# Expert blocks made in twos in a vision tower on eight cores of a Trainium2 chip

## The chip, the cores and the metric

The kernel runs on the 8 cores of one Trainium2 chip (two dies, cores 0 to 3 and 4 to 7). Each core works on 8 of the 64 images with all the weights, and the cores exchange nothing. The metric is the device time of the slowest core in microseconds (us), median of several runs. In the texts TensorE is the engine of the matmuls (PE in the rows, PEld its weight loads), VectorE is DVE, ScalarE is ACT, GpSimd is POOL, and SyncE, which here only issues DMAs, is SP.

## What is computed

Images of 96 x 96 become 36 patches and a class token each (S = 37, D = 192). Then follow attention with 12 heads of 64, a feed-forward part with quantized weights and inputs, attention with an erf weighting, attention with a softmax, and a mixture of experts, all with residual sums. The change lies in the last part, which in the reference is this (E = 8 experts, K = 2, FF = 768):

```python
logits = xf @ Wrouter
topk_w, topk_idx = jax.lax.top_k(logits, K)
topk_w = jax.nn.softmax(topk_w.astype(jnp.float32), axis=-1).astype(x.dtype)
we = jnp.zeros((N, E), x.dtype).at[jnp.arange(N)[:, None], topk_idx].add(topk_w)

def body(acc, expert):
    W1e, W2e, we_e = expert
    h = jax.nn.gelu(xf @ W1e, approximate=False)
    return (acc + we_e[:, None] * (h @ W2e), None)
out, _ = jax.lax.scan(body, jnp.zeros_like(xf), (W1, W2, we.T))
```

Every expert is computed for every token and weighted with its share `we`, which is zero for all but two experts.

## The kernel before

A core has N = 296 tokens, in T = 4 tiles of R = 74 tokens (two images each). They stand on the columns here: features on the partitions, tokens on the free axis. 32-bit products are split: a rounded high part (`F32R`, one pass through TensorE) and a rounded rest, the low part; a product is the sum of high by high, high by low and low by high.

**The inputs of the experts**, `xT`, have three planes of 128 x 296 (line 135). Plane 1 is the high part of features 0 to 127, plane 0 their low part. Of the 64 features left, plane 2 has the high part on rows 0 to 63 and the low part on rows 64 to 127. The layer norm writes those 64 features twice into `y`, so that their transpose stands on both halves of the rows. Per tile, `high_columns` (line 1043, ACT, one cast of 128 x 148 out of PSUM, line 1045) writes planes 1 and 2, and VectorE then subtracts for the low parts (lines 1349 and 1351). The router's matmuls (line 756, five per tile) read the same planes.

**The weights of an expert** come by two DMAs into one of two `est` buffers. ACT casts the high parts in four pieces (`expert_high`, lines 985 and 988), GpSimd subtracts for the low parts (`expert_low`, lines 447, 452, 453). `e1h` and `e1l` are high and low part of the first weight, 128 x 2 x 768; of the last 64 features both halves of the rows hold the same weights. Four slots hold experts.

**The stream of blocks.** Each expert's hidden layer is cut into FM = 6 blocks of 128 rows, 48 blocks in all. For block j:

- `up(j)` (line 770): five matmuls of 128 x 128 by 128 x 296 into PSUM bank j % 4 (line 782). `products` (line 745) lists them: low x by high w, high x by high w, high x by low w for features 0 to 127, then plane 2 by the high and by the low weights of the last 64 features, on 128 rows each.
- `gelu(j)` on ACT (line 1073) reads the bank into `graw` (a ring of 10). `gate(j)` on DVE (line 1418) multiplies by the shares of the expert, which `shares(e)` (line 798) has spread over 128 rows with two matmuls on 8 rows (line 808). `high(j)` on ACT (line 1079) rounds into `gh`, and `low(j)` on DVE (line 1425) writes the rest into `gl`; both are rings of 3.
- `down(j)` (line 785): five matmuls (lines 791, 792, 793, 795, 796) that add to banks 4 and 5 over all 48 blocks.

TensorE's order is written out in the loop at line 827: up(j) and down(j - 8) in turn (LAG = 8), the turning of the shares (line 823) after up(5), shares(0) after up(7), and shares(e + 1) ahead of every sixth down (before downs 3, 9, 15, ...). ACT's loop goes gelu(j), high(j - 6), and one piece of `expert_high` for the expert after next at four of six blocks. DVE goes gate(j + 1), low(j). Ahead of the stream stand the last transposes (line 514), the router (line 756) and the residual's transposes (line 817).

```python
            for j in range(E * FM + LAG):
                if j < E * FM:
                    up(j)
                if j == LAG - 3:
                    shares_turned()
                if j == LAG - 1:
                    shares(0)
                if j >= LAG and (j - LAG) % FM == 3 and (j - LAG) // FM + 1 < E:
                    shares((j - LAG) // FM + 1)
                if j >= LAG:
                    down(j - LAG)
```

The first attention (lines 562 to 577) has matmuls on 64 rows already: the scores of two heads, one on the upper and one on the lower 64 rows, taken in turn.

Of the kernel before, what the change touches and what calls it, by code (L numbers as in the profile page):

```python
# [6 lines left out]
F32R = mybir.dt.float32r  # L7
# [12 lines left out]
R = IPT * S  # L20
T = BC // IPT
N = T * R
# [3 lines left out]
K1 = D - K0  # L26
# [3 lines left out]
E, FF = 8, 768  # L30
FM = FF // 128
# [72 lines left out]
def build_program(nc, t):  # L104
    ctx = ExitStack()
    with ctx:
# [3 lines left out]
        def signals(stage, names):  # L110
            return {n: sem(f"{stage}_{n}") for n in names.split()}


        def put(where, name, shape, dt):
            size = 2 if dt == BF16 else 4
            for d in shape[1:]:
                size *= d
            got = nc.alloc_sbuf_tensor_at(name, shape, dt, offset=where[0])
            where[0] += (size + 31) // 32 * 32
            assert where[0] <= 229344, (name, where[0])  # L120
            return got


        ps = ctx.enter_context(nc.psum_tensor("ps", [128, 8, 512], F32))
# [3 lines left out]
        fix = [16512]  # L128
# [3 lines left out]

        xf = put(fix, "xf", [128, 2, N], F32)

        xT = put(fix, "xT", [128, 3, N], F32R)
        ident = put(fix, "ident", [128, 128], F32)
        identb = put(fix, "identb", [128, 128], BF16)
        posb = put(fix, "posb", [R, D], F32)
# [147 lines left out]
        def after(L, name, i):  # L286

            if name in ("tr", "xt"):
                return COLS[i // 2][name], 2 * TURNED.index(L) + i % 2 + 1
            return LN[i][name], L + 1  # L290
# [6 lines left out]
        X = signals("experts", "web up gelu gate gh gl down lowB out")  # L297
# [8 lines left out]
        def cols(i):  # L306
            return slice(i * R, (i + 1) * R)
# [190 lines left out]
        def _(pe):  # L498

            for c in range(NK // 2):  # L500
                pe.wait_ge(IN[f"x{c}"], 32)
                for i in range(T):
                    for k in (2 * c, 2 * c + 1):
                        mm = nc.tensor.matmul(ps[0:R, 2 * i, 0:D], xp[:, k, cols(i)], wtok[:, k, :],  # L504
                                              start=(k == 0), stop=(k == NK - 1))
# [241 lines left out]
            def products(hi, lo, a, b):  # L747
                return ((1, hi[:, 0, a:b]), (0, hi[:, 0, a:b]), (1, lo[:, 0, a:b]), (2, hi[:, 1, a:b]), (2, lo[:, 1, a:b]))
# [18 lines left out]
                     "turn6": of_layer(turn_rows, L6), "logits": router_logits})  # L767


            def up(j):  # L770
                e, m = divmod(j, FM)
                e1h, e1l, _ = slots[e % SLOTS]
                if m == 0:
                    pe.wait_ge(W["el"], 4 * e + 4)
                if j == 0:

                    pe.wait_ge(RT["raw"], 2)
                    residual_turned()
                if j >= 4:
                    pe.wait_ge(X["gelu"], j - 3)  # L780
                for n, (k, wt) in enumerate(products(e1h, e1l, 128 * m, 128 * m + 128)):
                    mm = nc.tensor.matmul(ps[:, j % 4, 0:N], wt, xT[:, k, :], start=(n == 0), stop=(n == 4))  # L782
                mm.then_inc(X["up"], 1)

            def down(j):
                e, k = divmod(j, FM)
                w2 = slots[e % SLOTS][2]
                first, last = j == 0, j == E * FM - 1
                pe.wait_ge(X["gl"], j + 1)
                high, low = gh[:, j % 3, :], gl[:, j % 3, :]  # L790
                nc.tensor.matmul(ps[:, 4, 0:N], w2[:, k, 0:K0], high, start=first, stop=False)  # L791
                nc.tensor.matmul(ps[:, 4, 0:N], w2[:, k, D + K1:2 * D], high, start=False, stop=False)  # L792
                nc.tensor.matmul(ps[:, 4, 0:N], w2[:, k, 0:K0], low, start=False, stop=last)  # L793

                nc.tensor.matmul(ps[:, 5, 0:N], w2[:, k, K0:D + K1], high, start=first, stop=False)  # L795
                mm = nc.tensor.matmul(ps[:, 5, 0:N], w2[:, k, K0:D + K1], low, start=False, stop=last)  # L796
                mm.then_inc(X["down"], 1)

            def shares(e):

                if e == 0:
                    pe.wait_ge(RT["weTl"], 1)
                    pe.wait_ge(RT["select"], 1)
                    pe.wait_ge(RT["resB"], 1)
                else:
                    pe.wait_ge(X["gate"], max(FM * (e - 1), 1))
                for part in range(2):
                    mm = nc.tensor.matmul(ps[:, 6 + e % 2, 0:N], select[:, e, :], weT[:, part, :],  # L808
                                          start=(part == 0), stop=(part == 1))
                mm.then_inc(X["web"], 1)  # L810

            def residual_turned():

                pe.wait_ge(RT["hx"], T)
                for c, (a, b) in enumerate(((0, K0), (K0, D))):
                    for i in range(T):
                        tr = nc.tensor.transpose(ps[0:b - a, 4 + 2 * c, cols(i)], hx[:, i, a:b], ident[0:R, 0:R])
                    tr.then_inc(RT["hxt"], 1)

            def shares_turned():  # L820
                pe.wait_ge(RT["we"], 1)
                for i in range(T):
                    tr = nc.tensor.transpose(ps[0:E, 7, cols(i)], we[:, i, :], ident[0:R, 0:R])
                tr.then_inc(RT["weT"], 1)


            for j in range(E * FM + LAG):
                if j < E * FM:
                    up(j)
                if j == LAG - 3:  # L830
                    shares_turned()
                if j == LAG - 1:
# [6 lines that stand above are left out]
        @block.scalar  # L839
        def _(act):  # L840
# [132 lines left out]
            def expert_high(e, c):  # L973
                e1h, _, e2 = slots[e % SLOTS]
                if c == 0:
                    act.wait_ge(e_in[e % 2], 32 * (e // 2) + 32)
                    if e == 0:
                        act.wait_ge(Q["ready"], 2)
                    elif e == 1:
                        act.wait_ge(F["res"], T)  # L980
                    elif e >= SLOTS:
                        act.wait_ge(X["down"], FM * (e - SLOTS + 1))
                raw1, raw2 = est[e % 2]
                if c < 2:
                    nc.scalar.copy(e1h[:, c, :], raw1[:, c * FF:(c + 1) * FF]).then_inc(W["eh"], 1)  # L985
                else:
                    k = slice((c - 2) * FM // 2, (c - 1) * FM // 2)
                    nc.scalar.copy(e2[:, k, 0:D], raw2[:, :].rearrange("p (k n) -> p k n", k=FM)[:, k, :]
                                   ).then_inc(W["eh"], 1)
# [52 lines left out]

            def high_columns(i):
                act.wait_ge(*after(L6, "tr", i))
                nc.scalar.copy(xT[:, 1:3, cols(i)], ps[:, 2 * i, 0:2 * R].rearrange("p (c r) -> p c r", c=2)
                               ).then_inc(COLS[i // 2]["xt"], 1)

            def logits_out(i):
                act.wait_ge(RT["logits"], i + 1)
                if i == 0:  # L1050
# [13 lines left out]
                     "scores2": at_scores2,  # L1064
                     "exp2": of_layer(exponentials, A2, prob1, float(HE) ** -0.5), "turn2_out": turned_out2,
                     "oturn2_out": of_layer(outputs_out, A2), "scores1": router_ready, "high6": high_columns, "logits_out": logits_out})


# [23 lines left out]
            for j in range(E * FM + LAG - 2):  # L1092
                e, m = divmod(j, FM)
# [12 lines left out]
        def _(dve):  # L1106
# [53 lines left out]
            def masks_in(_):  # L1160
                dve.wait_ge(IN["masks"], 16)
                nc.vector.tensor_copy(query_rows[:, :, :], mask_in[:, 0:2 * R].rearrange("p (a r) -> p a r", a=2)
                                      ).then_inc(C["masks"], 1)
                nc.vector.tensor_copy(key_cols[:, :], mask_in[:, 2 * R:2 * R + HR]).then_inc(C["masks"], 1)
                dve.wait_ge(IN["ident"], 16)
                nc.vector.tensor_copy(identb[:, :], ident[:, :]).then_inc(C["identb"], 1)
# [387 lines left out]
```

## Time and profile before

| | us |
|---|---|
| median of 3 runs | 262.26 (262.02 to 262.76) |
| the profiled execution | 262.23 |
| its span, slowest of 8 cores (cores 0 and 6) | 260.4 |
| spans of the cores | 256.8 to 260.4 |
| TensorE busy in the span | 223.9 (86%) |
| VectorE busy | 155.1 (60%) |
| ScalarE busy | 125.9 (48%) |
| GpSimd busy | 114.3 (44%) |

The span goes from a core's first to its last instruction; the profiled execution took 1.8 us more than it. Matmuls overlap: one of 0.30 us may begin 0.14 us after the one before, so the distance of starts tells the pace, and the duration the way through the array. A first matmul whose weight load was not hidden begins, in the rows, with that load. PEclk is the granted clock in tenths of 2.4 GHz.

### The profile page before, as it was taken

What the parts mean: (1) busy time and instruction counts of PE and PEld (TensorE: products, weight loads), DVE (VectorE), ACT (ScalarE), POOL (GpSimd) and SP (SyncE); (2) the same over time, 40 slices, a digit from 0 to 9 for tenths busy, and PEclk for the clock granted to TensorE, in tenths of its full rate; (3) what the DMA queues carried; (4) which work ended last, traced back from release to release, by engine and by line L of the source; (5) the groups of instructions that cost most, each with busy time, mean ns of one, the idle gap of its engine ahead of it and who ended that gap; (6) DMA issues with size and microseconds to landing.
All of it is one profiled execution on the core that took longest, in us unless ns stands there. A gap on an engine that the chain in (4) does not pass through costs nothing.

```text
span 260.4 us, 4548 instructions; the slowest of 8 cores (256.8 to 260.4 us)
## 1 busy us (share of the span) xinstructions
PE 223.9 (86%) x1690; PEld 197.6 (76%) x1690; DVE 155.1 (60%) x369; ACT 125.9 (48%) x279; POOL 114.3 (44%) x157
## 2 busy tenths in 40 slices
PE   0967899899984669898889999949979999999994
PEld 0847758659961368696778999938979999999993
DVE  0043160129888845753964381596277899997574
ACT  1001137457159541913024992105766887685551
POOL 4175008050278621490540063161696888983000
PEclk9997799999999559999679995575879999999999
DMA  6999599500000000005000004100034442400001
GB/s 141 213 240 309 112 264 279 225 1 3 4 3 0 0 0 3 1 0 213 1 0 3 0 3 173 41 1 0 3 102 148 176 178 86 161 1 1 3 0 35
DMA packets 6677, 20.35 MB, mean 78 GB/s; under 512 B 1320, under 2 KB 3048, under 8 KB 6336
## 3 DMA queue, kind: packets, MB, share of 16 engines
q1 hardware_dynamic: 5840, 18.64, 22.8%
q0 software_dynamic: 384, 0.84, 2.0%
q10 hardware_dynamic: 432, 0.59, 0.9%
q8 instruction: 13, 0.21, 0.4%
q14 instruction: 8, 0.07, 0.1%
HBM read 19.84 MB, written 0.23 MB: 77 GB/s over the span
## 4 chain that ended last, share of the span: by engine, by line
PE 72%; DVE 11%; DMA 7%; ACT 3%; SPq 2%; issue 2%; POOL 1%; DVEq 0%; ACTq 0%; POOLq 0%
PE ps L782 13%; DMA w<-in_w_dram 7%; PE ps L524 6%; PE ps L680 6%; PE ps L525 5%; PE ps L791 3%; PE ps L528 3%; PE ps L529 3%; PE ps L796 3%; PE ps L792 3%; PE ps L795 3%; PE ps L793 3%; PE ps L612 3%; PE ps L741 2%; PE ps L717 2%; PE ps L600 2%
## 5 line engine op out<-in xcount | busy, mean ns | idle before, releaser
L1425 DVE TENSOR_TENSOR gl<-graw,gh 128x296 fp32r<-128x296 f32 x48 | 39.4, 821 | 9.6 <-ACT gh L1079 8.6
L447 POOL TENSOR_TENSOR e1l<-est,e1h 128x768 fp32r<-128x768 f32 x16 | 30.2, 1907 | 24.0 <-ACT e1h L985 23.9
L782 PE MATMUL ps<-xT,e1h 128*128 128x296 f32 x144 | 36.5, 318 | 0.0
L524 PE MATMUL ps<-xf,w 128*128 128x148 f32 x108 | 26.2, 328 | 4.2 <-DMA w<-in_w_dram 2.0
L1073 ACT ACTIVATE graw<-ps 128x296 f32<-128x296 f32 x48 | 20.1, 419 | 18.8 <-PE ps L782 18.7
L782 PE MATMUL ps<-xT,e1l 128*128 128x296 f32 x96 | 28.9, 311 | 0.0
L782 PEld LDWEIGHTS ps<-xT,e1h 128*128 128x128 f32 x144 | 26.7, 205 | 0.2 <-issue 0.2
L525 PE MATMUL ps<-xf,w 128*128 128x148 f32 x108 | 25.6, 324 | 0.0
L524 PEld LDWEIGHTS ps<-xf,w 128*128 128x128 f32 x108 | 20.0, 221 | 5.2 <-ACT xf L846 2.6
L379 POOL TENSOR_TENSOR vare<-mv,eps_ln 74x1 f32<-74x1 f32 x24 | 5.5, 229 | 40.6 <-DVE mv L1115 40.3
L1418 DVE TENSOR_TENSOR graw<-graw,ps 128x296 f32<-128x296 f32 x48 | 21.6, 452 | 2.7 <-PE ps L808 2.7
L1079 ACT CAST gh<-graw 128x296 fp32r<-128x296 f32 x48 | 20.9, 435 | 3.0 <-DVE graw L1418 2.1
L525 PEld LDWEIGHTS ps<-xf,w 128*128 128x128 f32 x108 | 20.0, 220 | 0.0
L782 PEld LDWEIGHTS ps<-xT,e1l 128*128 128x128 f32 x96 | 19.5, 203 | 0.0
L1172 DVE TENSOR_REDUCE peak<-ps 74x12 f32<-74x888 f32 x8 | 8.6, 1075 | 18.0 <-PE ps L575 9.9
L680 PEld LDWEIGHTS ps<-V,Pt 74*74 74x74 f32 x192 | 17.6, 184 | 2.0 <-DVE Pt L1316 1.9
L680 PE MATMUL ps<-V,Pt 74*74 74x17 f32 x192 | 17.8, 243 | 1.5 <-DVE Pt L1316 1.5
L397 POOL TENSOR_TENSOR V<-V,bv_t 74x768 f32<-74x768 f32 x4 | 6.7, 1679 | 26.1 <-ACT V L882 26.1
L453 POOL TENSOR_TENSOR e<-est,e 128x384 fp32r<-128x384 f32 x16 | 17.2, 1076 | 0.0
L791 PE MATMUL ps<-gh,e 128*128 128x296 f32 x48 | 15.6, 325 | 1.4 <-DVE gl L1425 1.4
L504 PE MATMUL ps<-wtok,xp 128*74 128x192 f32 x48 | 9.9, 376 | 6.4 <-DMA xp<-in_x_dram 6.4
L796 PE MATMUL ps<-gl,e 128*128 128x296 f32 x48 | 14.6, 304 | 0.0
(194 smaller groups left out, 533.9 us busy)
## 6 DMA issues: line engine op xcount, KB each, us to landing
est<-in_moe_dram SPq DMA_DIRECT2D x8, 768.0 KB, 4.7
est<-in_moe_dram SPq DMA_DIRECT2D x8, 576.0 KB, 5.7
w<-in_w_dram SPq DMA_DIRECT2D x1, 1152.0 KB, 10.4
win_in<-in_win_dram SPq DMA_DIRECT2D x1, 1024.0 KB, 7.8
w<-in_w_dram SPq DMA_DIRECT2D x5, 192.0 KB, 9.1
xp<-in_x_dram SPq DMA_DIRECT2D x3, 296.0 KB, 6.9
wtok<-in_wtok_dram ACTq DMA_DIRECT2D x3, 192.0 KB, 5.9
wo<-in_wo_dram SPq DMA_DIRECT2D x1, 576.0 KB, 17.6
```

Source lines behind the costliest of these rows:

```text
L447: nc.gpsimd.tensor_tensor(e1l[:, c, :], raw, e1h[:, c, :].bitcast(F32), ALU.subtract).then_inc(W["el"], 1)
L453: nc.gpsimd.tensor_tensor(e2[:, k, D + K1:2 * D], raw[:, :, 0:K0], e2[:, k, 0:K0].bitcast(F32), ALU.subtract).then_inc(W["el"], 1)
L524: nc.tensor.matmul(ps[:, bank, a:a + HALF], w[:, 0, c:c + 128], xf[:, 0, at], start=True, stop=False)
L525: return nc.tensor.matmul(ps[:, bank, a:a + HALF], w[:, 1, c:c + 128], xf[:, 1, at], start=False, stop=True)
L680: mm = nc.tensor.matmul(ps[0:R, 2 * i, n * (HE + 1):(n + 1) * (HE + 1)], Pt1[:, i, n * R:(n + 1) * R], V1[:, i, n, :], start=True, stop=True)
L782: mm = nc.tensor.matmul(ps[:, j % 4, 0:N], wt, xT[:, k, :], start=(n == 0), stop=(n == 4))
L791: nc.tensor.matmul(ps[:, 4, 0:N], w2[:, k, 0:K0], high, start=first, stop=False)
L796: mm = nc.tensor.matmul(ps[:, 5, 0:N], w2[:, k, K0:D + K1], low, start=False, stop=last)
L1073: nc.scalar.activation(graw[:, j % RING, :], ps[:, j % 4, 0:N], ACT.Gelu).then_inc(X["gelu"], 1)
L1079: nc.scalar.copy(gh[:, j % 3, :], graw[:, j % RING, :]).then_inc(X["gh"], 1)
L1418: nc.vector.tensor_tensor(graw[:, j % RING, :], graw[:, j % RING, :], ps[:, 6 + j // FM % 2, 0:N], ALU.mult).then_inc(X["gate"], 1)
L1425: nc.vector.tensor_tensor(gl[:, j % 3, :], graw[:, j % RING, :], gh[:, j % 3, :].bitcast(F32), ALU.subtract).then_inc(X["gl"], 1)
```

## The change

`up_two(j)` is called for even j and makes blocks j and j + 1: first four matmuls on 128 rows for each, then the fifth of both on 64 rows, that of block j with rows 0 to 63 (plane 2) and that of block j + 1 with rows 64 to 127 (plane 3). Plane 3 holds the high part of the last 64 features on rows 64 to 127; ACT copies it out of PSUM, one copy more per tile. The fifth product leaves out low x by low w, which it had before.

```diff
-        xT = put(fix, "xT", [128, 3, N], F32R)
+        xT = put(fix, "xT", [128, 4, N], F32R)
...
-            def up(j):
+            def up_two(j):
                 e, m = divmod(j, FM)
                 e1h, e1l, _ = slots[e % SLOTS]
                 if m == 0:
...
-                if j >= 4:
-                    pe.wait_ge(X["gelu"], j - 3)
-                for n, (k, wt) in enumerate(products(e1h, e1l, 128 * m, 128 * m + 128)):
-                    mm = nc.tensor.matmul(ps[:, j % 4, 0:N], wt, xT[:, k, :], start=(n == 0), stop=(n == 4))
-                mm.then_inc(X["up"], 1)
+                for n in (j, j + 1):
+                    if n >= 4:
+                        pe.wait_ge(X["gelu"], n - 3)
+                    a = 128 * (n % FM)
+                    for p, (k, wt) in enumerate(((1, e1h[:, 0, a:a + 128]), (0, e1h[:, 0, a:a + 128]),
+                                                 (1, e1l[:, 0, a:a + 128]), (2, e1h[:, 1, a:a + 128]))):
+                        nc.tensor.matmul(ps[:, n % 4, 0:N], wt, xT[:, k, :], start=(p == 0), stop=False)
+                for n, plane in ((j, 2), (j + 1, 3)):
+                    rows = slice(K1 * (n - j), K1 * (n - j) + K1)
+                    a = 128 * (n % FM)
+                    nc.tensor.matmul(ps[:, n % 4, 0:N], e1l[rows, 1, a:a + 128], xT[rows, plane, :], start=False, stop=True
+                                     ).then_inc(X["up"], 1)
...
             for j in range(E * FM + LAG):
-                if j < E * FM:
-                    up(j)
+                if j < E * FM and j % 2 == 0:
+                    up_two(j)
...
             def high_columns(i):
                 act.wait_ge(*after(L6, "tr", i))
+                nc.scalar.copy(xT[K1:128, 3, cols(i)], ps[K1:128, 2 * i, R:2 * R])
                 nc.scalar.copy(xT[:, 1:3, cols(i)], ps[:, 2 * i, 0:2 * R].rearrange("p (c r) -> p c r", c=2)
                                ).then_inc(COLS[i // 2]["xt"], 1)
```

The first block of a pair and the second wait for the gelu that frees their bank, n - 4, each ahead of its own four matmuls.

## Rows read from the trace of the kernel before

**Rows 1.** The page, part 2: TensorE's busy tenths in 40 slices.
```profile
PE   0967899899984669898889999949979999999994
```
**Rows 2.** Chain of waits of core 0 in order of time: start us, us, what.
```profile
196.36 0.47 PE ps L808 x2
197.71 0.68 PE ps L782 x5
199.07 0.68 PE ps L782 x5
...
205.19 0.47 PE ps L808 x2
...
249.43 0.47 PE ps L808 x2
```
**Rows 3.** Windows of core 0: four stretches of 8.8 to 8.9 us, 196.5 to 231.9.
```profile
sum 35.40, PE 35.40 PEld 33.98 DVE 33.17 ACT 27.56 POOL 30.46; mean PE 8.85 PEld 8.49 DVE 8.29 ACT 6.89 POOL 7.62
```
**Rows 4.** Timeline of core 0, PE and its weight loads: start us, us, what.
```profile
204.89 0.30 PE L782 MATMUL ps<-xT,e1l 128*128 128x296 f32 x1
205.12 0.29 PEld L808 LDWEIGHTS ps<-weT,select 8*128 8x128 f32 x2 [0.18 <-issue]
205.12 0.54 PE L808 MATMUL ps<-weT,select 8*128 8x296 f32 x2
205.59 0.40 PE L791 MATMUL ps<-gh,e 128*128 128x296 f32 x1
205.83 0.30 PE L792 MATMUL ps<-gh,e 128*128 128x296 f32 x1
205.97 0.30 PE L793 MATMUL ps<-gl,e 128*128 128x296 f32 x1
```
**Rows 5.** Timelines: first attention's scores on core 6, and transposes (L600) on core 0.
```profile
32.98 0.88 PEld L575 LDWEIGHTS ps<-KT,QT 64*74 64x74 f32 x24 [0.35 <-issue]
32.98 1.02 PE L575 MATMUL ps<-KT,QT 64*74 64x74 f32 x24
33.93 0.62 PE L571 MATMUL ps<-key_cols,query_rows 71*74 71x444 f32 x2
...
151.37 0.94 PE L600 MATMUL ps<-ident,prob 74*74 74x74 f32 x12
```
**Rows 6.** Timeline of core 0 in up 0 to 7, TensorE.
```profile
184.53 0.45 PE L782 MATMUL ps<-xT,e1h 128*128 128x296 f32 x1
184.78 0.45 PE L782 MATMUL ps<-xT,e1l 128*128 128x296 f32 x1
```
**Rows 7.** Timeline of core 0 at the first down.
```profile
192.01 0.41 PE L791 MATMUL ps<-gh,e 128*128 128x296 f32 x1 [1.16 <-DVE gl L1425]
```
**Rows 8.** Timeline of core 0 at the router, image tile 3.
```profile
178.41 0.28 ACT L1045 CAST xT<-ps 128x148 fp32r<-128x148 f32 x1 [2.27 <-PE ps L514]
179.06 0.24 DVE L1351 TENSOR_TENSOR xT<-ps,xT 64x74 fp32r<-64x74 f32 x1
179.56 0.40 PE L756 MATMUL ps<-router_h,xT 128*74 128x8 f32 x2
```
**Rows 9.** Timelines of core 0 between shares, ACT and DVE.
```profile
201.15 0.42 ACT L1073 ACTIVATE graw<-ps 128x296 f32<-128x296 f32 x1 [0.61 <-PE ps L782]
201.79 0.84 ACT L985 CAST e1h<-est 128x768 fp32r<-128x768 f32 x1
...
205.19 1.74 DVE L1425 TENSOR_TENSOR gl<-graw,gh 128x296 fp32r<-128x296 f32 x1
207.23 0.48 DVE L1425 TENSOR_TENSOR gl<-graw,gh 128x296 fp32r<-128x296 f32 x1
```
**Rows 10.** Windows of core 6, and its chain of waits.
```profile
186.50:195.50 9.00, 7.57 (x42) 6.98 (x41) 5.89 (x11) 6.50 (x16) 8.58 (x8) 0.81 0.25 84
...
190.53 0.40 PE ps L791
...
249.45 0.47 PE ps L808 x2
```

## The prediction

> **What bounds the kernel now.** I read the page first. TensorE is busy 223.9 of 260.4 us, and the last third of its row, where the experts are, is nearly all nines [rows 1]. Then the chain of waits in order of time, for core 0, whose span is 260.4 us like that of the page's core 6. From the first up to the end it runs over the lines of the experts: up 0 to 7, the shares of expert 0, one passage DVE, ACT, DVE to the first down, then only TensorE until shares 7 at 249.4 us [rows 2], and a tail of downs to the last sums. Between two shares lie 8.84 us (196.36 to 205.19): six blocks of 1.36 us (197.71 to 199.07) and 0.66 for the shares. The windows of the four stretches from 196.5 to 231.9 us show on average TensorE busy 8.85 us, which is all of them, and DVE 8.29 [rows 3]. So the experts are bound by TensorE, and DVE stands close behind it: an expert could lose some 0.5 us and no more before DVE takes over.
>
> **The saving.** The change runs as many matmuls as before, 240 in up. It puts the fifth ones of two blocks on different halves of the rows, so that the two may stream together. At full clock one matmul follows the other every 0.14 us (205.83, 205.97 in the timeline, and ten of them make the 1.36 us of a block) [rows 4]. If the second is free, 24 pairs save 24 x 0.136 = 3.3 us. That two halves do stream together is visible: in the first attention the 24 matmuls on 64 rows of one image take 1.02 us [rows 5], less the 0.23 us that one lasts, so one per 0.034 us, where 12 transposes on 74 rows and as many columns in single file take 0.94 us, less their own length some 0.06 us each [rows 5]. Two start within a few ns of each other. The Trainium skill, "TensorE: Matmul & The Clock Gate", section "Measured speedup vs the span model", has a pack last as long as one matmul and some 4 ns for each further tile; taken alone it gives the whole 3.3 us, and it is the second rival's ground. The attention's row agrees that two halves run together.
>
> **The cost: two changes of the row layout per pair.** The kernel before shows such a change inside this stream. The shares matmuls stand on 8 rows between matmuls on 128 [rows 4]. From the last up matmul (204.89) to the first on 8 rows (205.12) are 0.23 us; the two on 8 rows take 0.47 (to 205.59); from the first down matmul to the second are 0.24. Sum 0.94 for four steps that would be 0.54 in plain file: 0.40 us more, for one entry and one exit. No wait for data stands there (the idle before the weight load is put down to issue, 0.18 us). What it consists of shows in the durations: the first matmul back on 128 rows lasts 0.40, those behind it 0.30 [rows 4], so 0.10 is a weight load no longer hidden, and about 0.1 is the old stream running out. The 64-row block of the first attention pays too: before its first weight load the weight path stands idle for 0.35 us with nothing to wait for [rows 5]. Hence I count it for 64 rows as well. The Trainium skill, "TensorEngine Tiling (Array Packing)", section "Key Properties", says that going to another tiling mode drains TensorE; it speaks against this change, and by it the saving of the paragraph above is not to be had. The shares' 0.40 us agree.
>
> For one pair in the new order, from the eighth full matmul to the second down matmul: entry 0.23; second half 0.01; both load their weights unhidden and stream together, so from there to the first down matmul the 0.47 of the two less the 0.14 of one step, 0.33; then 0.24. Sum 0.81 against 0.54: **+0.27 us per pair**. Bounds: if the 64-row exit costs what it does in the attention (from 33.77, the start of the last of the 24, to 33.93 is 0.16, and 222 more columns, at 0.136 us for 296, add 0.10), 0.23 + 0.01 + 0.26 + 0.24 = 0.74, +0.20. If the halves run one after the other, the full 0.94, +0.40. If nothing is paid, -0.14. I take 0.27, as its pieces come from matmuls of this size next to these very neighbours.
>
> **The sum, on core 0.** (a) Up 0 to 7 are four pairs ahead of the shares of expert 0. The first two run at half the granted clock, 1.2 GHz, where a step is 0.25 us [rows 6]; the matmul saved is worth 0.25 there, and with the switches at 0.40 as at full clock each costs 0.15. The third costs 0.27. The fourth is followed by the shares, which pay an entry anyway: 0.23 + 0.01 + 0.33 = 0.57 against 0.14 x 2 + 0.23 = 0.50, so 0.07. Together +0.64. (b) The first down waits for DVE, 1.16 us of idle after up 8 [rows 7]. The chain to it (shares, gate, high, low) moves later by the same 0.64. Into that idle now falls up 9 as well: the pair 8, 9 ends near 192.2, the first down may start near 192.65. So 38 up blocks instead of 39 stand behind that point: -0.68. (c) 19 pairs at +0.27: +5.13. (d) The extra copy on ACT, four of them, 64 x 74. The nearest rows are DVE's 64 x 74 at 0.24 and ACT's 128 x 148 at 0.28; I take 0.2. The last one delays the cast at 178.41, the two DVE steps behind it (the last at 179.06, 0.24 long), and the router matmuls of image 3 that begin at 179.56 [rows 8]: 0.26 us of slack there covers it, and without that cover it would be 0.2 us once. Taken as 0. (e) The second block of a pair now waits for a gelu one block younger. That is done long before: up 18 runs behind down 9, which starts at 205.59 [rows 4]; the gelu it may need (14) was at 201.15 [rows 9]. Behind this wait stand the pair's matmuls and two downs; nobody loses. (f) The tail after shares 7: all ups and downs 0 to 38 lie ahead of shares 7 as before, and what follows it is the same work, so it only moves. (g) xT grows by one plane; no DMA is added and no queue passed.
>
> Sum 0.64 - 0.68 + 5.13 = **+5.1 us**. The profiled execution took 262.23 us (span 260.4 and 1.8 around it), 0.03 under the median of 262.26: 267.3 us. On cores 3, 6 and 7 the clock fell to half after the idle of (b) (mean 0.81 from 186.5 to 195.5 us) and cost them 1.5 us (first down to shares 7: 190.53 to 249.45 on core 6, 192.01 to 249.43 on core 0 [rows 2, 7, 10]); core 0, without that fall, ends as late. With less idle the others may be spared this, which does not shorten the slowest, core 0 or 2.
>
> **Rivals.** *1. The halves run in single file* (+0.40 a pair): 19 x 0.40 - 0.68 + 2 x 0.29 + 0.40 + 0.20 = +8.1, 270.4 us. Against it stand the pairs of the first attention; for it, that those are of 74 columns and not of 296. 0.08. *2. Faster: the 64-row matmuls join the 128-row stream without running it out.* Place: each entry and exit. Then 3.3 us of matmuls and up 9's 0.3 to 0.68 go, as far as DVE's 8.3 us per expert lets them: about -3.5, 258.8 us. It decides as soon as entry and exit together cost under 0.14 us; the shares show 0.40. Chance 0.07. The Trainium skill, "TensorE: Matmul & The Clock Gate", section "The mechanism", has weight loads of another row group pulled ahead of running matmuls, which would do this; at the shares the weight load starts late, after its 0.18 us of idle, and the trace shows no such pulling. *3. Layout changes at half the price* (+0.0 to +0.1 a pair, since 64-row entries keep half of the array): 262 to 264 us. 0.06. *4. Late lows*: downs come in twos, 0.68 apart, and a low of DVE beside POOL's weight splitting lasts up to 1.74 instead of 0.48 [rows 9]. ACT makes gelu, high, an 0.84 weight cast, gelu, high for a pair, so that the odd block's high ends some 2.6 us after the pair's ups, its low up to 1.7 later, and its down is due at 2.7 + 0.3 + 0.7 = 3.7: up to 0.6 late. One or two pairs in each of the five experts with POOL at work: +1.5 to +3, near 269.5. For it: the low that starts at 205.19 ends at 206.93, and its down is due at 207.06 already now, going by the pace of the ten matmuls from 205.59 with the 0.11 of the switch. Against it: TensorE's period grows by 0.8 us an expert and DVE's 8.3 does not. 0.12. *5. The half clock catches core 0 or 2 too*: 268.8. 0.05. The forecast keeps 0.62.
>
> **The numbers.** 8 in 10: from 264.2 (19 pairs at 0.20 with the rest are +3.8, 266.0; below that the stalls and covers I may have missed, down to the upper edge of rival 3) to 270.4 (late lows, or single file). Some 0.3%, 0.8 us, is what a measurement of this kernel tells from no change. Faster 0.07 (rival 2), same 0.03 (the lower half of rival 3), slower 0.90 (its upper half and all the rest).
>
> **What would show it.** In the changed kernel's timeline: eight up matmuls 0.14 us apart, 0.23 to the first 64-row one, the second within 0.02 of it, both 0.40 long, 0.33 to the next full one, then 0.24. A period of 9.65 us between shares instead of 8.84. TensorE never waiting for DVE between shares 1 and shares 7 (rival 4 would put gl at down there), DVE at 8.3 of 9.65. Up 9 before the first down, whose idle shrinks from 1.16 to some 0.4. I am wrong if the two 64-row starts lie 0.14 or more apart, if entry or exit steps are near 0.14, or if the router's logits move by more than 0.1 us.

## The result, and the profile of the changed kernel

Slower, and by more than the range allowed: 272.87 us median of six runs (269.81 to 295.21) against 262.14 of the kernel before, ratio 1.038 with a 95% interval of [1.031, 1.045]. Two later series gave 1.026 [1.021, 1.030] and 1.027 [1.022, 1.033]. The forecast was 267.3 us, a ratio of 1.020. The ratios leave out executions in which one die was disturbed (295.21 us here, 272.37 in full_first8) and those over 1.5% above the fastest of their kernel; in each later series these are two of six (272.05 to 274.14 us), and the profiled executions of after_third and same_half are among those left out.

The stream of blocks came out as the rows of before had it. TensorE's timeline of core 0 around one pair:

```profile
213.88 0.30 PE L785 MATMUL ps<-xT,e1l 128*128 128x296 f32 x1
214.02 0.30 PE L785 MATMUL ps<-xT,e1h 128*128 128x296 f32 x1
214.25 0.41 PE L789 MATMUL ps<-xT,e1l 64*128 64x296 f32 x2
214.59 0.40 PE L798 MATMUL ps<-gh,e 128*128 128x296 f32 x1
214.83 0.30 PE L799 MATMUL ps<-gh,e 128*128 128x296 f32 x1
214.96 0.30 PE L800 MATMUL ps<-gl,e 128*128 128x296 f32 x1
```

The two 64-row matmuls (L789) last 0.41 us together, and one alone 0.40 (in each_64 below): they start within 0.01 us. The steps are 0.23, 0.34 (both halves and the exit) and 0.24, 0.81 in all, as worked out from [rows 4]. The chain of waits of core 0 has the shares at

```profile
196.28 0.46 PE ps L815 x2
205.91 0.46 PE ps L815 x2
...
254.07 0.46 PE ps L815 x2
```

9.63 us apart, 8.84 in [rows 2] and 9.65 in the forecast. DVE kept up; the windows of four such stretches (196.3 to 234.8 us), the counterpart of [rows 3]:

```profile
sum 38.50, PE 38.50 PEld 33.30 DVE 31.70 ACT 27.15 POOL 31.22; mean PE 9.62 PEld 8.32 DVE 7.93 ACT 6.79 POOL 7.81
```

What was not forecast stands ahead of shares 0. Windows of all cores from 181.8 to 188.6 us, while up 0 to 7 run; after the busy times comes the granted clock (1.00 is 2.4 GHz, 0.50 is 1.2). Cores 0, 3 and 4, which began up 0 within 1.1 us of each other:

```profile
core 0: us, PE busy (x) PEld busy (x) DVE busy (x) ACT busy (x) POOL busy (x), PEclk, DMA share, GB/s
181.80:188.60 6.80, 6.80 (x38) 5.61 (x37) 1.78 (x11) 4.23 (x9) 2.33 (x2) 0.74 0.00 0
...
core 3: us, PE busy (x) PEld busy (x) DVE busy (x) ACT busy (x) POOL busy (x), PEclk, DMA share, GB/s
181.80:188.60 6.80, 6.80 (x28) 5.70 (x26) 2.64 (x16) 3.70 (x8) 1.02 (x1) 0.50 0.00 0
188.60:191.00 2.40, 2.40 (x12) 1.85 (x12) 0.00 (x0) 1.59 (x5) 2.26 (x2) 0.51 0.03 7
core 4: us, PE busy (x) PEld busy (x) DVE busy (x) ACT busy (x) POOL busy (x), PEclk, DMA share, GB/s
181.80:188.60 6.80, 6.80 (x37) 5.62 (x35) 2.55 (x15) 4.25 (x9) 1.55 (x2) 0.70 0.01 2
```

On core 3 TensorE is as busy as on core 0, but at half clock all through and until 191 us, and the first window counts 28 matmuls where that of core 0 counts 38. Its up 0 to 7 take 10.6 us, those of core 0 8.6. Core 3 is the slowest of that execution, 268.0 us, and core 1 beside it had merely started later.

The stages from the traces, undisturbed cores first, in us:

| | before | changed |
|---|---|---|
| first up to shares 0 | 7.2 to 8.3 | 8.4 to 8.7; 10.6 on cores 3 and 5 |
| shares 0 to first down, core 0 | 2.57 | 2.44 |
| first down to shares 7 | 57.3 to 57.45; 58.9 on cores 3, 6, 7 | 62.15 to 62.20 on all |
| shares 7 to the last down matmul | 6.83 to 6.87 | 6.82 to 6.85 |

### The profile page after: what moved, and what is told of

Same layout as the page of the kernel before. It is cut to its first block, busy times and chain, and to the rows that moved or that the text cites. A ratio compares the mean times of both kernels' runs of the same rounds, so it can differ in the third digit from the quotient of the medians.

```text
span 268.0 us, 4552 instructions; the slowest of 8 cores (261.8 to 268.0 us)
## 1 busy us (share of the span) xinstructions
PE 232.3 (87%) x1690; PEld 198.0 (74%) x1690; DVE 154.1 (57%) x369; ACT 125.7 (47%) x283; POOL 114.5 (43%) x157
## 4 chain that ended last, share of the span: by engine, by line
PE 74%; DVE 11%; DMA 4%; ACT 3%; POOL 3%; issue 2%; ACTq 0%; DVEq 0%; POOLq 0%
PE ps L785 11%; PE ps L524 7%; PE ps L525 6%; PE ps L680 6%; PE ps L798 5%; DMA wtok<-in_wtok_dram 4%; PE ps L789 3%; PE ps L528 3%; PE ps L529 3%; PE ps L612 2%; PE ps L799 2%; PE ps L802 2%; PE ps L800 2%; PE ps L741 2%; PE ps L803 2%; PE ps L717 2%
## 5 line engine op out<-in xcount | busy, mean ns | idle before, releaser
L1433 DVE TENSOR_TENSOR gl<-graw,gh 128x296 fp32r<-128x296 f32 x48 | 38.6, 805 | 14.9 <-ACT gh L1087 14.4
L785 PE MATMUL ps<-xT,e1h 128*128 128x296 f32 x144 | 33.5, 323 | 0.0
L524 PE MATMUL ps<-xf,w 128*128 128x148 f32 x108 | 27.2, 339 | 2.1 <-ACT xf L853 1.8
L785 PEld LDWEIGHTS ps<-xT,e1h 128*128 128x128 f32 x144 | 25.7, 208 | 0.7 <-issue 0.7
L525 PE MATMUL ps<-xf,w 128*128 128x148 f32 x108 | 26.2, 329 | 0.0
L524 PEld LDWEIGHTS ps<-xf,w 128*128 128x128 f32 x108 | 20.8, 229 | 3.0 <-ACT xf L853 2.7
L525 PEld LDWEIGHTS ps<-xf,w 128*128 128x128 f32 x108 | 20.8, 228 | 0.0
L453 POOL TENSOR_TENSOR e<-est,e 128x384 fp32r<-128x384 f32 x16 | 18.5, 1158 | 0.0
L798 PE MATMUL ps<-gh,e 128*128 128x296 f32 x48 | 17.5, 365 | 0.5 <-DVE gl L1433 0.5
L514 PE MATMUL ps<-ident,y 74*128 74x74 f32 x32 | 5.6, 290 | 11.2 <-DVE y L1127 7.1
L785 PE MATMUL ps<-xT,e1l 128*128 128x296 f32 x48 | 15.3, 319 | 0.0
## 6 DMA issues: line engine op xcount, KB each, us to landing
win_in<-in_win_dram SPq DMA_DIRECT2D x1, 1024.0 KB, 10.4
```

The costliest lines, as they stand in the source:

```text
L453: nc.gpsimd.tensor_tensor(e2[:, k, D + K1:2 * D], raw[:, :, 0:K0], e2[:, k, 0:K0].bitcast(F32), ALU.subtract).then_inc(W["el"], 1)
L524: nc.tensor.matmul(ps[:, bank, a:a + HALF], w[:, 0, c:c + 128], xf[:, 0, at], start=True, stop=False)
L525: return nc.tensor.matmul(ps[:, bank, a:a + HALF], w[:, 1, c:c + 128], xf[:, 1, at], start=False, stop=True)
L785: nc.tensor.matmul(ps[:, n % 4, 0:N], wt, xT[:, k, :], start=(p == 0), stop=False)
L1433: nc.vector.tensor_tensor(gl[:, j % 3, :], graw[:, j % RING, :], gh[:, j % 3, :].bitcast(F32), ALU.subtract).then_inc(X["gl"], 1)
```

## The experiments

Every series below ran with the kernel before on the same chip. "Late cores" are those of the eight in the profiled execution whose time from first up to shares 0 is at least 1.6 us longer than the longest of the kernel's other cores (in each_64, than those of the other kernels).

| kernel | median us | ratio to before, 95% interval | first up to shares 0 | late cores | first down to shares 7 |
|---|---|---|---|---|---|
| after_again | 270.11 | 1.026 [1.021, 1.030] | 7.9 to 8.7 | 3 (10.5 to 11.6) | 62.2, one late core 61.95 |
| after_third | 270.51 | 1.027 [1.022, 1.033] | 8.6 to 8.8 | 3 (10.6 to 11.6) | 62.2, two late cores 61.9 and 63.4 |
| pair_128 | 261.66 | 1.000 [0.997, 1.002] | 7.2 to 8.3 | 0 | 57.1 to 57.4 |
| full_first8 | 267.09 | 1.018 [1.015, 1.021] | 8.0 to 8.4 | 0 | 62.2 |
| tiled_first8 | 265.45 | 1.011 [1.007, 1.015] | 8.3 to 8.6 | 1 (11.6) | 57.1 to 57.5, the late core 56.9 |
| full_first4 | 267.45 | 1.019 [1.014, 1.024] | 7.2 to 8.6 | 0 | 62.2 |
| tiled_first4 | 263.22 | 1.004 [1.001, 1.006] | 8.4 to 8.7 | 2 (10.3, 10.4) | 57.1 to 57.4, one late core 56.7 |
| same_half | 275.99 | 1.050 [1.042, 1.059] | 9.1 to 9.3 | 3 (12.6) | 64.2, late cores 65.4 to 65.7 |
| each_64 | 284.71 | 1.083 [1.073, 1.093] | 15.0 | 8 | 72.6 to 72.8, two at 71.7 |
| no_fifth | 257.97 | 0.984 [0.977, 0.990] | 6.4 to 7.1 | 0 | 54.6 to 55.7 |
| copy_only | 262.48 | 1.003 [1.000, 1.006] | 6.9 to 8.4 | 0 | 57.3 to 57.6, three at 58.8 |
| pair_only | 261.09 | 0.996 [0.993, 0.999] | 7.2 to 8.4 | 0 | 57.1 |

**The changed kernel again (after_again).** No edit.

> The changed kernel again, for the spread of its executions and a second look at all eight cores. In its profile a core without disturbance loses 5.1 us against before (shares 0 to shares 7 and the start), but the median is 10 us slower. Theory A (two layout changes per pair, and on top the half clock holding on longer while up 0 to 7 run, as on cores 3 and 5: 10.6 us from the first up to shares 0, where the others take 8.4 to 8.7): first down to shares 7 is 62.2 us on all cores again, one to three cores have over 10 us ahead of shares 0, median 269 to 274. Theory B (the clock also falls within the stream of blocks in some executions): first down to shares 7 is over 63.5 us on at least one core, with a half-clock stretch in it. Theory C (the stages ahead of the experts became slower): the first up starts over 184 us on the slowest core.

Theory A: three late cores, none with a longer stream. Theories B and C fall: first down to shares 7 is 62.2 us (61.95 on core 3), and the first up begins at 182.7 us at the latest. What the half clock costs shows over the executions compared: from span and mean clock of a core follows its time at half clock, 2 x (1 - clock) x span. Cores between 57 and 60 us of it have a median span of 263.85 us, in before's series 258.25: **+5.6 us**. Of before's 112 cores none was over 64 us (4 of 480 in all series together, none over 65); here 2 of 32 were, in the first series 9 of 48, up to 72 us and a span of 272.0. The slowest core stood 2.0 us over the median core in before, 5.9 in the first series, and here 3.0 over the executions of the ratio and 4.8 over all six.

**Order in twos without layout changes (pair_128), and without plane and copy (pair_only).**

```diff
-                    nc.tensor.matmul(ps[:, n % 4, 0:N], e1l[rows, 1, a:a + 128], xT[rows, plane, :], start=False, stop=True
+                    nc.tensor.matmul(ps[:, n % 4, 0:N], e1l[:, 1, a:a + 128], xT[:, 2, :], start=False, stop=True
```

> Blocks in twos and the extra plane as in the changed kernel, but both fifth matmuls on 128 rows as before: no layout change is left. Theory A: all of the loss goes and up 9's place in the idle before the first down stays, so 0.7 us under before, 261.4 (if DVE keeps up), never over before + 0.5; first up to shares 0 as before (7.2 to 8.3 us). Rival (the order in twos costs by late lows or late gelus, whatever the rows): over before by 1 us or more, with TensorE waiting for gl between shares. Theory C (plane or copy): still several us slower than before.

> The order in twos on its own: all fifth matmuls on 128 rows, no fourth plane, no extra copy. From the run that had plane and copy: first down to shares 7 57.1 us where before has 57.3, since the 0.68 us of up 9 in the first idle is mostly given back at down 1, which waits for its low (0.4 us). So 261.7, the same as before within 0.3%; slower by over 0.5 would mean the order itself costs.

The loss is gone: all of it hangs on the layout changes. pair_128 equals before; the 0.7 us that it was to gain is not there. pair_only is a little faster than before, 0.996 with the interval under 1, and so the best version here whose output is whole. Of the 0.68 us that up 9 was to save by running in the first idle, the stream shows 0.2 to 0.3 (57.1 for 57.35). The timeline of core 0 in pair_only says where the rest went:

```profile
192.06 0.41 PE L798 MATMUL ps<-gh,e 128*128 128x296 f32 x1 [0.40 <-DVE gl L1432]
192.30 0.90 DVE L1432 TENSOR_TENSOR gl<-graw,gh 128x296 fp32r<-128x296 f32 x1
...
193.25 0.40 PE L798 MATMUL ps<-gh,e 128*128 128x296 f32 x1 [0.25 <-DVE gl L1432]
```

Down 1 now follows down 0 with no up between, and its low begins only at 192.30. From 192.06 to 193.25 are 1.19 us for a down of 0.68 and 0.10 for a weight load that is no longer hidden: 0.4 us of waiting that before did not have (there up 9 stood in it). The order in twos changed one thing more: after the first idle the clock fell on three cores each of before and copy_only, on one of no_fifth, and on none of pair_128 and pair_only. How much of the 0.4% is that, no run parts.

**Full rows in the first eight blocks, 64 rows in the rest (full_first8), and the reverse (tiled_first8).**

```diff
+                    if j < 8:
+                        nc.tensor.matmul(ps[:, n % 4, 0:N], e1l[:, 1, a:a + 128], xT[:, 2, :], start=False, stop=True
+                                         ).then_inc(X["up"], 1)
+                    else:
```

> The changed kernel with the fifth matmuls of blocks 0 to 7 on 128 rows, those of 8 to 47 on 64: no layout change while the clock is still at half. Theory A: first up to shares 0 is at most 8.3 us on every core, first down to shares 7 62.2; the spread of the runs shrinks to that of before; median before + 4.5 (266.5). Theory B: still executions at 270 or over, as the stream of blocks behind shares 0 is that of the changed kernel.

> The reverse: only blocks 0 to 7 have the fifth matmuls on 64 rows, 8 to 47 on 128. Theory A: first down to shares 7 is 56.7 us (57.35 less one up block); first up to shares 0 is 8.6 us on most cores and over 10 on some; median 262 to 265, with the slowest cores those with over 10 us. Theory B: as pair_128 within 0.5 us, 261.5 to 262.5, with few executions above.

They split the loss. With the 40 later blocks alone no core is late, the slowest core stands 2.1 us over the median one as in before, and the ratio is 1.018, 4.7 us of 262 (265.5 to 267.4 us, apart from the 272.37). With the first eight alone the stream is pair_128's, yet 1.011, 2.9 us, where the price of layout changes gives 0.6: one core is late, with 11.6 us to shares 0. It was not the last core of that execution, but in three of the six the slowest core had 68 us at half clock, more than any core of pair_128 (65.0). The stream was expected at 56.7 us and took 57.1, by the waiting of down 1 just shown.

**Which of the first blocks (full_first4, tiled_first4).** The same edit with `j < 4`, and its reverse.

> The changed kernel with the fifth matmuls of blocks 0 to 3 on 128 rows, those of 4 to 47 on 64. [...] If only the layout changes made while the clock is still low delay it: no core over 9 us from the first up to shares 0, median as full_first8 + 0.3 (267). If those of blocks 4 to 7 delay it as well: one or more cores over 10 us, median nearer to 269 to 272.

> Only blocks 0 to 3 have the fifth matmuls on 64 rows, four layout changes at all, two pairs' worth; all others on 128 rows in the order in twos. By the price of layout changes alone: +0.3 us over the plain order in twos, 261.9. If these four changes hold the half clock: one or more cores over 9.5 us from the first up to shares 0 and the slowest core 2 us or more above the plain order's in many executions, median 263 to 266, as for blocks 0 to 7 (265.5).

Blocks 4 to 7 on 64 rows leave the clock alone: no late core, 1.019 like full_first8. Four layout changes in blocks 0 to 3 are enough to make two cores late. The median of tiled_first4 is 263.22 us, at the low end of the 263 to 266 expected, 2.1 us over that of pair_only in the same series; the copy and the two pairs account for 0.6 of it. The rest goes with late cores: leaving out the one at 283.74 us, in ten of 12 executions the slowest core had 61.2 to 62.2 us at half clock, as the two late cores of the profile have (61.6 and 62.1), where in pair_only one of 12 was over 58.1.

**No running together (same_half).** Both fifth matmuls on rows 0 to 63.

```diff
-                    rows = slice(K1 * (n - j), K1 * (n - j) + K1)
+                    rows = slice(0, K1)
...
-                    nc.tensor.matmul(ps[:, n % 4, 0:N], e1l[rows, 1, a:a + 128], xT[rows, plane, :], start=False, stop=True
+                    nc.tensor.matmul(ps[:, n % 4, 0:N], e1l[rows, 1, a:a + 128], xT[rows, 2, :], start=False, stop=True
```

> The changed kernel with both fifth matmuls of a pair on rows 0 to 63 and plane 2 (plane 3 is written and not read): as many layout changes, but the two halves can't stream together. Theory A (a pair costs entry 0.23, 0.00 between the halves, exit 0.33, next 0.24): the two now start 0.24 us apart and the exit is 0.22, so 0.94 instead of 0.81 for the four steps; shares to shares 10.05 us instead of 9.64, first down to shares 7 64.7 instead of 62.2, median some 3 over the changed kernel. If running together were worth nothing: as the changed kernel, 62.2.

Timeline of core 0:

```profile
215.03 0.30 PE L785 MATMUL ps<-xT,e1h 128*128 128x296 f32 x1
215.25 0.54 PE L789 MATMUL ps<-xT,e1l 64*128 64x296 f32 x2
215.72 0.40 PE L798 MATMUL ps<-gh,e 128*128 128x296 f32 x1
215.96 0.30 PE L799 MATMUL ps<-gh,e 128*128 128x296 f32 x1
```

0.22 + 0.47 + 0.24 = 0.93 us for the four steps, against 0.81. The shares stand 10.03 us apart (10.05 expected) and 9.63 in the changed kernel, so running together is worth 0.13 us a pair, as supposed. The stream took 64.2 us, 2.0 more than the changed kernel's (64.7 was expected). Three cores were late, by over 3 us.

**Twice the layout changes (each_64).** The kernel before with every fifth matmul on rows 0 to 63.

```diff
                 for n, (k, wt) in enumerate(products(e1h, e1l, 128 * m, 128 * m + 128)):
-                    mm = nc.tensor.matmul(ps[:, j % 4, 0:N], wt, xT[:, k, :], start=(n == 0), stop=(n == 4))
+                    rows = slice(0, K1) if n == 4 else slice(0, 128)
+                    mm = nc.tensor.matmul(ps[:, j % 4, 0:N], wt[rows], xT[rows, k, :], start=(n == 0), stop=(n == 4))
```

> The kernel before with the fifth matmul of every single block on rows 0 to 63 (it leaves out low x by low w): no pairs, no plane, 48 entries and exits instead of 24. Theory A: per block 0.23 + 0.33 + 0.24 = 0.80 for three steps of 0.41 us, so +0.39 a block, shares to shares 8.84 + 2.36 = 11.2 us, first down to shares 7 57.35 + 39 x 0.39 = 72.6, and twice the layout changes while the clock is low, so as many or more cores with over 3 us beyond the others ahead of shares 0. Median 280 to 286. Rival (the changed kernel loses by its pairing, not by layout changes): under 270.

First down to shares 7 took 72.6 us, to the tenth as worked out, but by luck. The shares are 10.93 us apart and not 11.2, since one block in six stands right before the shares, which pay an entry anyway. What the stream saved by that it lost again, as the half clock lasted some 4 us into it. Timeline and three windows from the first up on, core 0:

```profile
216.08 0.29 PE L783 MATMUL ps<-xT,e1h 128*128 128x296 f32 x1
216.30 0.40 PE L783 MATMUL ps<-xT,e1l 64*128 64x296 f32 x1
216.63 0.41 PE L792 MATMUL ps<-gh,e 128*128 128x296 f32 x1
216.88 0.30 PE L793 MATMUL ps<-gh,e 128*128 128x296 f32 x1
```
```profile
175.40:180.40 5.00, 5.00 (x18) 3.61 (x15) 2.62 (x16) 2.72 (x5) 1.02 (x1) 0.50 0.00 0
180.40:185.40 5.00, 5.00 (x14) 3.65 (x15) 0.00 (x0) 2.69 (x5) 3.21 (x2) 0.50 0.02 3
185.40:190.40 5.00, 5.00 (x18) 3.35 (x17) 0.46 (x1) 2.15 (x5) 2.74 (x5) 0.50 0.00 0
```

With an entry and an exit in every block the clock did not rise on any core in the 15 us that up 0 to 7 took, though TensorE counts as busy all the time: what grows is the delay, and the number of cores that have it.

**Four matmuls instead of five (no_fifth).** The list of products cut to its first four.

> The kernel before without the fifth matmul of each block; its output lacks high x by low w (and low by low) of the last 64 features. It shows how near DVE, ACT and GpSimd stand: if TensorE alone set the pace, shares to shares would be 8.84 - 0.82 = 8.02 us and first down to shares 7 52.0. I expect DVE (8.3 us busy an expert while GpSimd splits weights) to hold experts 1 to 4 at 8.4 to 8.6 us and let experts 5 to 7 have 8.0: 53.5 to 54.5, median 256 to 258. The rule that the faster rival of the prediction would have reached 258.8 at best is thereby measured.

The stream took 54.6 to 55.3 us (55.7 on one core) instead of 53.5 to 54.5; the shares of core 0 are 8.5 to 9.1 us apart in experts 1 to 5, and TensorE waited for gl five times, 1.7 us in all. So even without the fifth matmuls 2.2 us of the stream is all there is, of 5.3 in matmuls: DVE's lows hold it, a little harder than supposed; what GpSimd's work beside them adds was not tested.

**The extra copy alone (copy_only).**

> The kernel before with the fourth plane and the extra copy of ACT alone, the plane never read. Theory A: within 0.2 us of before (262), the router's four images as before since the slack of 0.26 us covers the 0.2 of the last copy. Theory C (the moved buffers or the copy cost): over 1 us slower.

1.003 with an interval that touches 1 decides nothing, but the traces do. From TensorE's last step of the attention's projection to the first up, every core of every kernel with the copy is 0.27 us later (17.03 for 16.77 us, from the thirteenth last matmul of line 695). Timelines of core 0, before and copy_only, at tile 0:

```profile
169.81 0.46 PE L514 MATMUL ps<-ident,y 74*128 74x74 f32 x2
170.30 0.28 ACT L1045 CAST xT<-ps 128x148 fp32r<-128x148 f32 x1
170.91 0.24 DVE L1351 TENSOR_TENSOR xT<-ps,xT 64x74 fp32r<-64x74 f32 x1
171.18 0.61 DVE L1129 SCALAR_TENSOR_TENSOR y<-x,mv,gains 74x192 f32<-74x192 f32 x2
```
```profile
168.65 0.46 PE L514 MATMUL ps<-ident,y 74*128 74x74 f32 x2
169.20 0.22 ACT L1045 CAST xT<-ps 64x74 fp32r<-64x74 f32 x1
169.43 0.28 ACT L1046 CAST xT<-ps 128x148 fp32r<-128x148 f32 x1
170.01 0.24 DVE L1352 TENSOR_TENSOR xT<-ps,xT 64x74 fp32r<-64x74 f32 x1
170.28 0.61 DVE L1130 SCALAR_TENSOR_TENSOR y<-x,mv,gains 74x192 f32<-74x192 f32 x2
```

From the transposes to the layer norm of tile 1 are 1.37 us before and 1.63 with the copy. DVE works in order: the lows of tile 0 wait for ACT's cast, and behind them stands the norm of the next tile, on which the whole chain hangs.

**A third series (after_third).** No edit.

> The changed kernel a third time: its first series stood 3.8% over before, its second 2.6%, while the kernels without layout changes in the first blocks stand at 1.8 to 1.9%. If the difference is the number of cores per execution that keep the half clock (9 of 48 cores over 64 us at half clock in the first series, 2 of 32 in the second): again a typical core of 263.9 us, 5.7 over before's 258.2, first down to shares 7 62.2 us on undisturbed cores, some cores over 10 us ahead of shares 0, and a median anywhere from 268.5 to 273. If the second series was the true size and the first an accident: median 269 to 270.5 and no core over 64 us at half clock.

Three late cores again, 1.027, 6 of 32 cores over 64 us at half clock. On one of them the half clock lasted until 199.7 us, into the stream, whose 63.4 us come near the 63.5 of theory B. The two repeats agree with each other; the first series' 1.038 lies above both. In part that is what the ratios leave out: over all six executions each, the medians of the repeats are 1.031 times before's (270.11 to 261.94 and 270.51 to 262.50). The rest is open.

Which cores are late is not chance alone. The traces record when the granted clock changed. In the six profiled executions with layout changes among blocks 0 to 3, each_64 left aside, it had last fallen 4.5 to 4.8 us before the first up on 13 of 48 cores, and all 13 were late (the rise came 8.9 to 19.3 us after the first up). On 33 it had fallen 5.4 to 6.4 us before, and none was late (3.9 to 4.9 us). Two had been at half clock for over 24 us, and one of these was late. In the kernels without such layout changes 12 cores had fallen 4.4 to 4.8 us before, and none was late: 2.3 to 2.4 us on six, 5.5 to 5.6 on six. So in these traces a core was late where both came together, the layout changes and this distance. Windows of core 3 of the changed kernel (fallen 4.5 us before) and of core 3 of pair_only (4.4), from just behind the fall to the first up and twice after it:

```profile
core 3: us, PE busy (x) PEld busy (x) DVE busy (x) ACT busy (x) POOL busy (x), PEclk, DMA share, GB/s
177.60:181.80 4.20, 3.31 (x25) 3.19 (x26) 2.70 (x11) 1.17 (x6) 0.75 (x2) 0.50 0.00 0
181.90:184.00 2.10, 2.10 (x10) 1.88 (x8) 1.60 (x9) 1.80 (x3) 0.15 (x1) 0.50 0.00 0
184.40:187.30 2.90, 2.90 (x12) 2.27 (x10) 0.98 (x6) 0.73 (x2) 0.47 (x1) 0.50 0.00 0
```
```profile
176.20:180.30 4.10, 3.28 (x25) 3.16 (x26) 2.60 (x11) 0.93 (x5) 0.68 (x2) 0.50 0.00 0
180.40:182.50 2.10, 2.10 (x11) 2.10 (x10) 1.62 (x9) 1.83 (x3) 0.12 (x1) 0.50 0.00 0
182.90:185.80 2.90, 2.90 (x25) 2.85 (x25) 0.97 (x6) 2.23 (x6) 0.78 (x2) 1.00 0.00 0
```

In the last window TensorE is busy all through on both; the granted clock is 0.50 with 12 matmuls on the late core and 1.00 with 25 on the other.

## Why the prediction was wrong

Its layout step was right, its sum for a core nearly so, and the time of the slowest of eight was not.

- **The saving and the price of layout changes** held: 0.81 us for the four steps, 9.63 us between shares. Running together was real (0.13 us a pair by same_half) and not enough. The Trainium skill, "TensorEngine Tiling (Array Packing)", section "Key Properties", has a change of the tiling mode drain TensorE; the trace agrees, with 0.23 us to the first 64-row matmul and 0.34 from there back to 128 rows where a plain step is 0.14. Rival 1 falls with the 0.01 us between the halves, rivals 2 and 3 with the 0.23 and the 0.34.
- **(a) Up 0 to 7**: +0.64 forecast; core 0 went from 8.26 to 8.62, +0.36, and 0.13 came back by the first down. So it was where the clock rises in time. Where it doesn't, the term is +2 to +3.4, and it was set at one value for all.
- **(b) Up 9 in the idle**: -0.68 forecast. Down 1 became late behind down 0, and 0.2 to 0.3 was left. The text looked for what waits for gl in the steady stream and not at the second down.
- **(c) 19 pairs**: +5.13 forecast, +5.03 measured (62.15 against pair_128's 57.12), 0.26 a pair. Stream (b) and (c) together 62.15 - 57.35 = +4.80, forecast +4.45; the difference is that of (b).
- **(d) The copy**: forecast 0, measured 0.27 on every core. I followed its last instance, where the slack covered it. The first instance had none, through DVE's order.
- **(e), (f)** held: no wait for a gelu, the tail 6.83 us. **Rival 4, late lows**, did not come: TensorE's waits on core 0 from 196 to 254 us are none.
- **The sum** for a core on time: +5.1 forecast. These pieces make 0.36 - 0.13 + 4.80 + 0.27 = +5.3; the spans of typical cores give +5.6.
- **The step that failed is rival 5**, the half clock, at a chance of 0.05 and a price of 1.5 us. It was looked for in the idle before the first down, where it had struck in [rows 10]. There it vanished, as said: no core of the changed kernel fell back. It came one stage earlier, as a rise delayed on some cores by the layout changes among up 0 to 3, which cost a late core 2 to 3 us up to shares 0. In the profiled executions 22 of 56 cores were late where blocks 0 to 3 had 64-row matmuls (three of the changed kernel, tiled_first8, tiled_first4, same_half, each_64), and none of 56 where they had not (before, pair_128, pair_only, full_first8, full_first4, no_fifth, copy_only). The term that the sum put at nothing is the distance of the slowest core from the typical one: it grew from 2.0 to 5.9 us in the first series, and with the +5.6 that makes 9.5 of the 9.9 us that the ratio of 1.038 stands for. By the ratios of full_first8 (1.018) and of the changed kernel (1.026 to 1.038) the late cores are worth 0.8 to 2% of the time, 2 to 5 us.
- **Core 0 as the measure** was the second half of that error. Late cores differ from execution to execution, and in all three profiled executions of the changed kernel the last core was a late one. A sum on one core, even the slowest, says nothing of a term that strikes some cores.

Open: what in a layout change delays the rise. The pauses at entry and exit and the half-filled array come together in all these kernels, and no run parts them. Open too is why lateness goes with the time from the clock's last fall to the first up.

## What to carry to other kernels

Before putting matmuls on part of the rows to save array time, count the layout changes: an entry and an exit cost 0.40 us here at 296 columns, three plain matmuls' time, so a pair of halves that saves one matmul loses. Several pairs in a row would share one entry and exit; from 0.40 against the 0.14 that each pair saves, three would about break even (an estimate, no run here tried it). Such changes should stay out of the first stretch of matmuls after an idle, while the clock is still low. On eight cores, price what strikes some cores by the slowest of them, and follow an added copy at its first instance as well as at its last.

## What the runs showed of the hardware that was not expected

The clock's rise is sensitive to what TensorE does and not only to its being busy: with a layout change about every 0.9 us (16 in the 15 us of up 0 to 7) it stayed at 1.2 GHz throughout on all eight cores, with half as many changes or fewer it rose in time on five to seven cores of eight, and with a plain stream always, 2.3 to 5.6 us after the first up. With layout changes, who was late went with when the clock had last fallen: all 13 cores with the fall 4.5 to 4.8 us before the first up were late, and none of the 33 with 5.4 to 6.4 us (each_64 left aside). Two matmuls of 64 x 128 by 296 columns on different halves of the rows cost 0.01 us more than one.
